# Causal attention with separate 64-wide queries and keys, scores in two banks each, values by halves, every batch written out

## The chip, the cores and the metric
One core of a Trainium2 chip (trn2) runs the whole program. TensorE (PE in the profile) multiplies, its weight loads are shown as PEld; VectorE (DVE), ScalarE (ACT) and GpSimd (POOL) work element by element, and SyncE (SP) issues transfers. The metric is the device time of one execution in microseconds.

## The reference, cut to what matters
The program is two layers of a small transformer with mixtures of experts, over 16 batches of 256 tokens, 128 wide. What is changed is the attention of the second layer (layer 1), with 16 heads, queries, keys and values 64 wide:

```python
Q = jnp.einsum('bmd,hdk->bhmk', x, P_q)
K = jnp.einsum('bmd,hdk->bhmk', x, P_k)
V = jnp.einsum('bmd,hdv->bhmv', x, P_v)
logits = jnp.einsum('bhmk,bhnk->bhmn', Q, K) * math.sqrt(D_K)
logits = jnp.where(causal[None, None], logits, -jnp.inf)
key_weights = jax.nn.softmax(logits, axis=-1)
o = jnp.einsum('bhmm,bhmv->bhmv', key_weights, V)
y = jnp.einsum('bhmv,hdv->bmd', o, P_o)
```

Each token's own softmax weight alone scales its own value. Beside the attention the same layer routes every token to two of 16 experts (a ranking of all tokens, a scatter of rows, the experts, a gather, and a weighted sum into the result).

## The kernel before
The program is written per engine, and each engine runs its list in order; semaphores tie the lists together. Layer 0 (up to some 770 us of the profile) and the experts of both layers aren't touched.

**Preparation.** After layer 0 the rows gathered from its experts are added up (L1020 on DVE, from gathers L436 on POOL), normalised into XN, and routed (L1634, L1646). Beside that PE turns the query, key and output weights (L1671) and multiplies, for each head, key by query weights with 64 rows each (L1679) into AH, a 128x128 matrix a head. ACT copies these.

**Steps.** Layer 1's attention works in groups of four heads, four groups g to a batch b, n = 4b + g from 0 to 63; I call such a group a step. For each one PE makes U = AH x (`keys`, L1702) into banks 0 and 1, ACT copies it (L711), and PE multiplies x by U: the early scores, first 128 queries against first 128 keys, for four heads at once into bank 2 (L1711) with the causal mask added by an identity matmul (L1712), and the late ones, the other 128 queries against 256 keys, into banks 3 and 4 (L1716, L1719). DVE takes the maxima (L1238, L1240), ACT exponentiates and sums (L719, L724), POOL multiplies with the identity to pick the diagonal (L510, L512), and DVE sums that (L1245). Per batch and half k of its tokens, one batch late, come: the values of all 16 heads into banks 5 and 6, from high and low fp32r parts in six matmuls of 512 columns (L1728), their weighing on DVE (L1258), transposes (L1734), ACT's copy (L734) and the output product (L1744) with its addition (L1264). x of the next batch is turned on PE (L1693) from a buffer xs that SP fills, and copied three times by DVE (L1228, L1229, L1231).

**Order.** It is written out by hand in a function `sequence` for each engine, called in loops of two batches at a time. In batches 0 to 2 DVE puts six pieces of the ranking of tokens after each pair of maxima. From step 12 on POOL issues three scatters a step (L427). After batch 8 (step 35, BEFORE = 9) the experts run by themselves on PE (L1755 to L1777). After them POOL gathers four rows in most steps (L436) and DVE combines them (L1020), twelve rows a batch in batches 9 to 12 and four in each later one. The loops address these with register values.

Of the kernel before, what the change touches and what calls it, by code (L numbers as in the profile page):

```python
# [15 lines left out]
F32 = mybir.dt.float32  # L16
# [19 lines left out]
w_turned w_turned_copied w_ordered pq_turned pq_copied pk_turned pk_copied a_made a_copied po_turned po_copied  # L36
# [11 lines left out]
def build(nc, A, out):  # L48
# [27 lines left out]
    with ExitStack() as ctx:  # L76
# [6 lines left out]
        xs_staged = [ctx.enter_context(nc.semaphore(f"xs_staged{p}")) for p in range(2)]  # L83
# [72 lines left out]
        with ExitStack() as early:  # L156
            praw = sb("praw", [P, HEADS, DK], F32, early)
            kraw = sb("kraw", [P, HEADS, DK], F32, early)
            oraw = sb("oraw", [P, HEADS, DV], F32, early)
            PqT = sb("PqT", [P, HEADS // 2, D], F32, early)  # L160
            PkT = sb("PkT", [P, HEADS // 2, D], F32, early)
# [28 lines left out]
        xH, xL = ([sb(f"x{n}{p}", [P, S], F32R) for p in range(2)] for n in ("H", "L"))  # L190
# [10 lines left out]
        O1T = sb("O1T", [P, HEADS // 2, P])  # L201
# [19 lines left out]
        def by_row(ap):  # L221

            return ap.rearrange("d (g r) -> d r g", g=GROUPS)

# [4 lines left out]
        def _(sp):  # L229
# [105 lines left out]
            sp.wait_ge(s["xn_ready"], 2 * NT)  # L335

            def stage1(b, p):

                if not isinstance(b, int):
                    sp.wait_ge(s["x1_ready"], b - 1)  # L340
                sp.dma_start(xs[p][:, :, :], XN[:, ds(2 * b, 2), :]).then_inc(xs_staged[p], 16)

            stage1(0, 0)
            stage1(1, 1)
            with sp.Fori(0, BEFORE // 2) as h:
                for p in range(2):
                    stage1(2 * h + p + 2, p)

# [31 lines left out]
            with sp.Fori(BEFORE // 2, B // 2 - 1) as h:  # L380
                for p in range(2):
                    stage1(2 * h + p + 2, p)

# [3 lines left out]
            for first_tile, end in zip([0] + ends, ends):  # L387
                sp.wait_ge(s["combined"], TOP * NT + TOP * end)
                if end == NT:

                    sp.wait_ge(s["y_added"], NT)
# [5 lines left out]
        def _(pool):  # L397
# [103 lines left out]
            for n in range(TOP * NT):  # L501
                gather(0, n)

# [11 lines left out]
            for n in range(4 * BEFORE):  # L515
# [3 lines left out]
                m = 3 * (n - 4 * RANKED)  # L519
                for m in range(max(m, 0), min(max(m + 3, 0), TOP * NT)):  # L520
# [3 lines left out]
            sent = 0  # L524
# [10 lines left out]
        def _(act):  # L535
# [156 lines left out]
            act.wait_ge(s["pq_turned"], 1)  # L692
            act.activation(PqT[:, :, :], ps_s.rearrange("p b (c d) -> p (b c) d", d=D), ACT.Copy).then_inc(s["pq_copied"], 1)
            act.wait_ge(s["pk_turned"], 1)
            act.activation(PkT[:, :, :], ps_t.rearrange("p b (c d) -> p (b c) d", d=D), ACT.Copy).then_inc(s["pk_copied"], 1)
            act.wait_ge(s["po_turned"], 1)
            act.activation(PoT[:, :, :], ps_m.rearrange("p b (c d) -> p (b c) d", d=D), ACT.Copy).then_inc(s["po_copied"], 1)
            act.wait_ge(s["a_made"], 1)
            act.activation(AH[:, :, :].rearrange("p (c a) d -> p a c d", a=2), ps[:, 0:4, :].rearrange("p (a b) (c d) -> p a (b c) d", a=2, d=D), ACT.Copy, scale=float(DK) ** 0.5).then_inc(s["a_copied"], 1)
            root(4)  # L700
            route(1)
# [4 lines left out]
            def copy_u(b, g):  # L706

                if not (isinstance(b, int) and b == 0 and g < 2):
                    act.wait_ge(s["s1_ready"], 4 * b + g - 1)
                act.wait_ge(s["u_ready"], 4 * b + g + 1)  # L710
                act.activation(U[g % 2][:, :, :], ps_s.rearrange("p b (c q) -> p (b c) q", c=2), ACT.Copy).then_inc(s["u_copied"], 1)  # L711

            def exps1(b, g, p):
                n, gp = 4 * b + g, g % 2
                if not (isinstance(b, int) and b == 0 and g < 2):
                    act.wait_ge(s["diag_masked"], 2 * n - 2)
                act.wait_ge(s["max0_ready"], n + 1)
                for i in range(4):
                    last = act.activation(EX0[gp][:, i, :], ps[:, 2, i * P:(i + 1) * P], ACT.Exp, bias=nm[gp][:, 0, i:i + 1],  # L719
# [3 lines left out]
                for i in range(4):  # L723
                    last = act.activation(EX1[gp][:, i, :], ps[:, 3 + i // 2, (i % 2) * S:(i % 2 + 1) * S], ACT.Exp, bias=nm[gp][:, 1, i:i + 1],  # L724
# [3 lines left out]
            def ahead(b, g):  # L728

                copy_u(b + (g + 2) // 4, (g + 2) % 4)  # L730

            def copy_o(b, k, dst=O1T[:, :, :], bank=5):
                act.wait_ge(s["o1_turned"], 2 * b + k + 1)
                act.activation(dst, ps[:, bank:bank + 2, :].rearrange("p b (c t) -> p (b c) t", t=P), ACT.Copy).then_inc(s["o1_copied"], 1)  # L734

            def sequence(b, p, last=False, prev=True):
# [1141 lines left out]
```

## Time and profile before

| | us |
|---|---|
| median of 3 runs | 1386.88 (1386.67 to 1389.07) |
| the profiled execution | 1388.93, its span 1387.1 |
| PE busy | 1255.3 (90%) |
| PE weight loads | 847.9 (61%) |
| DVE busy | 869.8 (63%) |
| ACT busy | 777.5 (56%) |
| POOL busy | 537.8 (39%) |
| PE's granted clock, mean | 0.909 of full speed |

The profile is one execution. Busy shares are averages over stages with different limits, so the prediction reads them stage by stage. In a row of a timeline the first number is the start in us from the span's start, the second how long it took; "x8" is the number of instructions in it, and the bracket says how long the engine sat idle before it and what ended that. The duration of a matmul includes the time in which its results run out of the array, so a matmul starts before the one ahead has ended. An fp32 matmul of the code shows as two instructions.

### The profile page before, as it was taken

The numbers are of one execution on the slowest core, as the hardware profiler recorded it, in microseconds if no ns is written. First come the engines' busy times: TensorE is split into PE (matmuls) and PEld (weight loads), VectorE is DVE, ScalarE is ACT, GpSimd is POOL, SyncE is SP. The second block draws the span as 40 slices with busy tenths as digits, with TensorE's granted clock in tenths as the row PEclk, the third lists the DMA queues.
The fourth block names the chain that finished last, engine by engine and source line by source line (L and its number), as shares of the span: only waits on it lengthen the run. The fifth ranks groups of instructions, "written<-read, shape, count | busy, mean of one in ns | idle before, by whom it ended". The sixth has DMA issues, their size and how long they took to land.

```text
span 1387.1 us, 24933 instructions
## 1 busy us (share of the span) xinstructions
PE 1255.3 (90%) x8613; PEld 847.9 (61%) x8613; DVE 869.8 (63%) x1339; ACT 777.5 (56%) x1826; POOL 537.8 (39%) x556
## 2 busy tenths in 40 slices
PE   3899999999999999999985676999999899999998
PEld 2555555557555557988733543666666776666666
DVE  6667777775687874222264478855665233899775
ACT  3677667665357774433442233677677323666674
POOL 5122331162026760000077112368776001777643
PEclk9589999897589999999955578999999999999999
DMA  5122331110112326767524000000001463112100
GB/s 162 55 108 109 128 141 49 48 47 32 39 53 89 108 87 176 204 201 201 153 69 98 21 8 1 8 20 33 34 31 55 122 173 104 33 33 63 38 8 23
DMA packets 131376, 109.73 MB, mean 79 GB/s; under 512 B 19504, under 2 KB 115296, under 8 KB 131296
## 3 DMA queue, kind: packets, MB, share of 16 engines
q1 hardware_dynamic: 119216, 81.12, 19.7%
q0 software_dynamic: 11072, 27.28, 6.0%
q8 instruction: 50, 0.82, 0.2%
q10 hardware_dynamic: 1008, 0.26, 0.1%
q14 instruction: 30, 0.25, 0.1%
HBM read 49.38 MB, written 31.46 MB: 58 GB/s over the span
## 4 chain that ended last, share of the span: by engine, by line
PE 56%; DVE 18%; issue 7%; SPq 7%; POOL 5%; DMA 3%; ACT 3%; DVEq 0%; POOLq 0%; ACTq 0%
PE ps L1439 8%; PE ps L1702 6%; PE ps L1424 5%; PE ps L1716 5%; PE ps L1404 4%; DVE negm L883 4%; DVE X L1020 3%; PE ps L1777 3%; POOL got L436 3%; PE ps L1744 3%; PE ps L1383 3%; PE ps L1764 3%; PE ps L1711 2%; PE ps L1728 2%; SPq L285 2%
## 5 line engine op out<-in xcount | busy, mean ns | idle before, releaser
L883 DVE TENSOR_REDUCE negm<-ps 128x4 f32<-128x1024 f32 x256 | 311.1, 1222 | 115.4 <-PE ps L1404 113.2
L591 ACT ACTIVATE probs<-ps 128x1024 f32<-128x1024 f32 x256 | 261.0, 1025 | 153.4 <-PE ps L1424 152.3
L436 POOL DMA_INDIRECT got<-yg,slot_from x128 | 121.8, 951 | 204.8 <-DMA yg<-ey 168.5
L1439 PE MATMUL ps<-probs,va 128*32 128x256 f32 x2048 | 186.9, 441 | 4.2 <-ACT probs L591 0.6
L510 POOL TENSOR_TENSOR DG<-EX,ident 128x512 f32<-128x512 f32 x64 | 82.7, 1293 | 251.0 <-ACT EX L719 248.0
L1424 PEld LDWEIGHTS ps<-rows 32*128 32x128 f32 x1024 | 86.8, 209 | 131.6 <-issue 104.3
L1424 PE MATMUL ps<-rows 32*128 32x256 f32 x1024 | 144.1, 363 | 7.0 <-DVE negm L883 5.9
L719 ACT ACTIVATE EX<-ps,nm 128x128 f32<-128x128 f32 x256 | 90.6, 368 | 90.5 <-DVE nm L1238 90.5
L1404 PE MATMUL ps<-rows 31*128 31x256 f32 x1024 | 122.0, 319 | 13.9 <-DVE negm L883 6.7
L1716 PE MATMUL ps<-U,xT 128*128 128x512 f32 x256 | 130.9, 607 | 3.2 <-ACT EX L724 3.2
L1702 PE MATMUL ps<-xT,AH 128*128 128x256 f32 x512 | 128.0, 395 | 5.3 <-DVE xL L1231 4.1
L724 ACT ACTIVATE EX<-ps,nm 128x256 f32<-128x256 f32 x256 | 118.5, 487 | 19.2 <-DVE nm L1240 18.3
L447 POOL CAST nat<-qk 128x512 fp32r<-128x512 f32 x32 | 19.6, 612 | 271.4 <-ACT qk L569 138.1
L602 ACT ACTIVATE eg<-ps,b1T 128x256 f32<-128x256 f32 x160 | 62.8, 475 | 87.4 <-PE ps L1587 87.3
L1702 PEld LDWEIGHTS ps<-xT,AH 128*128 128x128 f32 x512 | 97.7, 199 | 20.7 <-DVE xL L1231 5.1
L1404 PEld LDWEIGHTS ps<-rows 31*128 31x128 f32 x1024 | 89.9, 211 | 27.9 <-DVE negm L883 8.8
L1240 DVE TENSOR_REDUCE nm<-ps 128x4 f32<-128x1024 f32 x64 | 78.1, 1221 | 40.1 <-PE ps L1719 40.1
L1020 DVE SCALAR_TENSOR_TENSOR X<-got,tw,X 128x128 f32<-128x128 f32 (+1 forms) x128 | 68.4, 545 | 42.5 <-DMA got<-yg,slot_from 35.2
L512 POOL TENSOR_TENSOR DG<-EX,ident 128x512 f32<-128x512 f32 x64 | 82.9, 1296 | 29.9 <-ACT EX L724 24.4
L1598 PE MATMUL ps<-ew,eg 128*128 128x128 f32 x640 | 79.9, 278 | 2.4 <-DMA ew<-in_L_ffn_w_dram 2.2
L1439 PEld LDWEIGHTS ps<-probs,va 128*32 128x32 f32 x2048 | 43.4, 114 | 57.4 <-issue 39.8
L1598 PEld LDWEIGHTS ps<-ew,eg 128*128 128x128 f32 x640 | 74.6, 192 | 6.0 <-issue 3.6
(252 smaller groups left out, 2211.7 us busy)
## 6 DMA issues: line engine op xcount, KB each, us to landing
rows<-nat SPq DMA_DIRECT2D x96, 256.0 KB, 3.2
ew<-in_L_ffn_w_dram SPq DMA_DIRECT2D x80, 256.0 KB, 2.8
xg<-zeros POOLq DMA_DIRECT2D x20, 512.0 KB, 3.3
ex<-xg SPq DMA_DIRECT2D x40, 128.0 KB, 2.2
yg<-ey SPq DMA_DIRECT2D x40, 128.0 KB, 2.1
ex<-xg SPq DMA_DIRECT2D x16, 320.0 KB, 3.4
yg<-ey SPq DMA_DIRECT2D x16, 320.0 KB, 2.8
ew<-in_L_ffn_w_dram SPq DMA_DIRECT2D x32, 128.0 KB, 3.0
```

What stands on the lines that cost most here:

```text
L436: pool.indirect_dma_start(out=got[n % 8][:, :], out_offset=None, in_=yg[l], in_offset=bass.IndirectOffsetOnAxis(ap=slot_from[:, k, t:t + 1 ...
L591: act.activation(probs[:, u % 2, :, :], turned_at(n, u).rearrange("p b (g q) -> p (b g) q", g=2), ACT.Exp, scale=SCALE).then_inc(s["exp_do ...
L719: last = act.activation(EX0[gp][:, i, :], ps[:, 2, i * P:(i + 1) * P], ACT.Exp, bias=nm[gp][:, 0, i:i + 1], accum_out=den[p][:, 0, 4 * g + ...
L724: last = act.activation(EX1[gp][:, i, :], ps[:, 3 + i // 2, (i % 2) * S:(i % 2 + 1) * S], ACT.Exp, bias=nm[gp][:, 1, i:i + 1], accum_out=d ...
L883: dve.tensor_reduce(negm[n % 2][:, sq, :].rearrange("p (d r) -> p d r", d=2)[:, :, at:at + 2], plain_at(n, u).rearrange("p b (g k) -> p b ...
L1020: dve.scalar_tensor_tensor(out=x, in0=got[4 * parity + n][:, :], scalar=tw[:, k, ds(2 * h + t, 1)], in1=x, op0=ALU.mult, op1=ALU.add).then ...
L1404: last = pe.matmul(dst[:, di, dg * S:(dg + 1) * S], rows[j][r, 2 * c + dg, 0, sq * P:(sq + 1) * P], rows[j][r, 2 * c + dg, 1, :], start=Tr ...
L1424: last = pe.matmul(dst[:, di, dg * S:(dg + 1) * S], rows[j][r, 2 * c + dg, 1, kt * P:(kt + 1) * P], rows[j][r, 2 * c + dg, 0, :], start=Tr ...
L1439: last = pe.matmul(pv_at[32 * x:32 * x + 32, c * S:(c + 1) * S], va[j][:, kt].rearrange("p a b e -> p (a b e)")[:, at:at + 32], probs[:, u ...
L1598: last = pe.matmul(ps[:, 6 + p, k * D:(k + 1) * D], ex[p]["g"][:, f, k * P:(k + 1) * P], ex[p]["w2"][:, f, :], start=(f == 0), stop=(f == ...
L1702: last = pe.matmul(ps_s[:, i // 2, (i % 2) * S:(i % 2 + 1) * S], AH[:, 4 * g + i, :], xT[p][:, :], start=True, stop=True)
L1716: pe.matmul(ps[:, 3 + x, :], xT[p][:, P:2 * P], U[gp][:, 2 * x:2 * x + 2, :], start=True, stop=False)
```

## The change
The product AH is gone. PE makes queries and keys themselves, for two heads at a time, from the high and low fp32r parts of x and of the weights: three matmuls of 256 columns for each pair of heads, twelve a step, in place of four fp32 matmuls (eight records). ACT scales the query weights and rounds both to their high parts, POOL subtracts these to get the low parts, behind its last gather of layer 0; ACT and DVE wait for that ahead of routing. Scores are then products of 64 rows, head by head, with a head in the lower and one in the upper half of the rows, which go to banks 2 and 3 (early) and 4 and 5 (late); each bank has its mask. Values, weighing, transposes and their copy go in halves of 8 heads through bank 6, one half a step, five to seven steps behind the scores; the output product stays in bank 7. x is turned from XN itself and copied as fp32r high and low parts only, in three buffers. All 16 batches are written out without loops, in functions `cycle` in place of `sequence`. Gathers and combining after the experts come evenly, five in two steps. The ranking comes in three pieces after the early and three after the late maxima. The last four halves of values go to banks of their own at the end. Output rows are sent when both sums are complete.

```diff
-        AH = sb("AH", [P, HEADS, D])
+        PqH, PqL, PkH, PkL = (sb(f"P{n}", [P, HEADS * DK], F32R) for n in ("qH", "qL", "kH", "kL"))
...
-        xs = [sb(f"xs{a}", [P, QT, D]) for a in range(2)]
...
+            pool.wait_ge(s["p_high"], 1)
+            pool.tensor_tensor(PkL[:, :], flat(kraw), PkH[:, :].bitcast(F32), ALU.subtract).then_inc(s["p_low"], 1)
+            pool.wait_ge(s["p_high"], 2)
+            pool.tensor_tensor(PqL[:, :], flat(praw), PqH[:, :].bitcast(F32), ALU.subtract).then_inc(s["p_low"], 1)
...
-                if (n % 4 or n == 4 * BEFORE) if n < 4 * (BEFORE + 4) else n % 4 == 1:
-                    for m in range(sent, min(sent + 4, TOP * NT)):
-                        gather(1, m)
-                    sent = min(sent + 4, TOP * NT)
+                for m in range(fetched(n - CUT - 1), fetched(n - CUT)):
+                    gather(1, m)
...
+            act.wait_ge(s["p_loaded"], 64)
+            act.activation(flat(praw), flat(praw), ACT.Copy, scale=float(DK) ** 0.5).then_inc(s["pq_scaled"], 1)
+            act.activation(PkH[:, :], flat(kraw), ACT.Copy).then_inc(s["p_high"], 1)
+            act.wait_ge(s["pq_scaled"], 1)
+            act.activation(PqH[:, :], flat(praw), ACT.Copy).then_inc(s["p_high"], 1)
...
+            def cycle(n):
+                exps1(n)
+                if n >= 5 and n != CUT:
+                    copy_o(n - 5)
+                if n + 2 <= LAST:
+                    copy_u(n + 2)
...
+            def weigh(i, dst=O1[:, :], bank=6):
+                b, k, h = half_of(i)
+                dve.wait_ge(s["v1_ready"], i + 1)
+                dve.tensor_tensor(dst[:, 512 * h:512 * h + 512].rearrange("p (h v) -> p h v", v=DV), ps[:, bank, :].rearrange("p (h v) -> p h v", v=DV),
+                                  share[b % 2][:, k, 8 * h:8 * h + 8].unsqueeze(2).broadcast_to([P, 8, DV]), ALU.mult).then_inc(s["o1_ready"], 1)
...
+            def cycle(n, chain=iter(())):
+                b, g = n // 4, n % 4
+                max0(n)
+                for _ in range(3):
+                    next(chain, None)
+                if n >= 2:
+                    diagonal(n - 2)
+                if g == 1 and b >= 1:
+                    shares(b - 1)
+                if g == 0 and b >= 2:
+                    add_y(b - 2, 0)
+                if g == 2 and b >= 2:
+                    add_y(b - 2, 1)
+                max1(n)
+                for _ in range(3):
+                    next(chain, None)
+                if n >= 5 and n != CUT:
+                    weigh(n - 5)
+                if g == 0 and b + 1 < B:
+                    turn_l1(b + 1)
+                for m in range(fetched(n - CUT - 3), fetched(n - CUT - 2)):
+                    collect(m)
...
-            def keys(b, g, p):
+            def queries_keys(n):
+                b, g = n // 4, n % 4
                 pe.wait_ge(s["x1_copied"], b + 1)
-                if not isinstance(b, int) or 4 * b + g:
-                    pe.wait_ge(s["u_copied"], 4 * b + g)
-                for i in range(4):
-                    last = pe.matmul(ps_s[:, i // 2, (i % 2) * S:(i % 2 + 1) * S], AH[:, 4 * g + i, :], xT[p][:, :], start=True, stop=True)
+                if n:
+                    pe.wait_ge(s["u_copied"], n)
+                for t, (high, low) in enumerate(((PqH, PqL), (PkH, PkL))):
+                    for c in range(2):
+                        at = slice(P * (2 * g + c), P * (2 * g + c + 1))
+                        for i, (w, x) in enumerate(((low, xH), (high, xL), (high, xH))):
+                            last = pe.matmul(ps[:, t, c * S:(c + 1) * S], w[:, at], x[b % 3][:, :], start=(i == 0), stop=(i == 2))
                 last.then_inc(s["u_ready"], 1)
-            def scores1(b, g, p):
-                n, gp = 4 * b + g, g % 2
-                pe.wait_ge(s["u_copied"], 4 * b + g + 1)
-                if not (isinstance(n, int) and n == 0):
+            def early(n):
+                u = U[n % 2]
+                pe.wait_ge(s["u_copied"], n + 1)
+                if n:
                     pe.wait_ge(s["exp0_done"], n)
-                pe.matmul(ps[:, 2, :], xT[p][:, 0:P], U[gp][:, :, 0:P], start=True, stop=False)
-                pe.matmul(ps[:, 2, :], identb[:, :], tri0[:, :, :], start=False, stop=True).then_inc(s["s0_ready"], 1)
-                if not (isinstance(n, int) and n == 0):
+                for c in range(2):
+                    for r in range(2):
+                        h = slice(DK * r, DK * r + DK)
+                        pe.matmul(early_at(2 * c + r), u[h, c, 0:P], u[h, 2 + c, 0:P], start=(c == 0), stop=False)
+                for r in range(2):
+                    last = pe.matmul(ps[:, 2 + r, 0:S], identb[:, :], tri0[:, 0:2, :], start=False, stop=True)
+                last.then_inc(s["s0_ready"], 1)
+            def late(n):
+                u = U[n % 2]
+                if n:
                     pe.wait_ge(s["exp1_done"], n)
-                for x in range(2):
-                    pe.matmul(ps[:, 3 + x, :], xT[p][:, P:2 * P], U[gp][:, 2 * x:2 * x + 2, :], start=True, stop=False)
-                    late = ps[:, 3 + x, :].rearrange("p (i k) -> p i k", i=2)[:, :, P:2 * P]
-                    last = pe.matmul(late, identb[:, :], tri0[:, 0:2, :], start=False, stop=True)
+                for c in range(2):
+                    for r in range(2):
+                        h = slice(DK * r, DK * r + DK)
+                        pe.matmul(late_at(2 * c + r), u[h, c, P:2 * P], u[h, 2 + c, :], start=(c == 0), stop=False)
+                for r in range(2):
+                    masked = ps[:, 4 + r, :].rearrange("p (c k) -> p c k", c=2)[:, :, P:2 * P]
+                    last = pe.matmul(masked, identb[:, :], tri0[:, 0:2, :], start=False, stop=True)
                 last.then_inc(s["s1_ready"], 1)
...
+            def cycle(n):
+                b, g = n // 4, n % 4
+                early(n)
+                if n >= 6:
+                    turn_o(n - 6)
+                if n >= 7 and n != CUT:
+                    if n == CUT + 1:
+                        output1(CUT - 7)
+                    output1(n - 7)
+                late(n)
+                if n >= 5 and n != CUT:
+                    values1(n - 5)
+                if g == 0 and b + 1 < B:
+                    turn_x1(b + 1)
+                if n + 2 <= LAST:
+                    queries_keys(n + 2)
+                if n == 2:
+                    sums(1, ps[:, 6, 0:NT * E1], ps[:, 7, 0:NT * E1])
+                if n == 3:
+                    pe.wait_ge(s["sums_kept"], 2)
+                    pe.wait_ge(s["pv_low"], 1)
```

## Rows read from the trace of the kernel before

**Rows 1.** Busy time by stage: stretch, length, each engine's busy time (instructions), PE's clock, DMA.
```profile
809.00:914.00 105.00, 87.22 (x343) 53.62 (x342) 86.56 (x120) 56.69 (x215) 32.73 (x24) 0.92 0.01 5
914.00:1078.80 164.80, 162.69 (x778) 111.81 (x776) 100.08 (x126) 115.28 (x415) 123.40 (x112) 1.00 0.11 36
1170.00:1306.00 136.00, 128.27 (x580) 83.19 (x579) 120.65 (x146) 87.40 (x317) 94.99 (x88) 1.00 0.16 44
```

**Rows 2.** The chain that ended last, 969 to 998: start us, us, what.
```profile
969.02 1.39 PE ps L1728 x6
...
986.08 0.87 PE ps L1734 x8
986.95 0.86 PE ps L1711 x2
987.81 0.22 PE ps L1712
988.02 0.86 PE ps L1716 x2
988.88 0.11 PE ps L1719
...
989.96 1.79 PE ps L1744 x16
991.75 1.73 PE ps L1702 x8
...
996.49 1.39 PE ps L1728 x6
```

**Rows 3.** Timeline of DVE: the first maximum, and that of step 11 after the ranking.
```profile
809.26 0.69 DVE L1238 TENSOR_REDUCE nm<-ps 128x4 f32<-128x512 f32 x1 [8.48 <-PE ps L1712]
...
899.01 0.68 DVE L1238 TENSOR_REDUCE nm<-ps 128x4 f32<-128x512 f32 x1
```

**Rows 4.** Timeline of PE, two groups with the same number of rows.
```profile
1002.46 1.04 PE L1734 MATMUL ps<-ident,O 128*128 128x128 f32 x8
1003.33 1.03 PE L1702 MATMUL ps<-xT,AH 128*128 128x256 f32 x4
```

**Rows 5.** Timeline of PE, 756 to 765: 64-row operands.
```profile
761.12 2.06 PE L1679 MATMUL ps<-PqT,PkT 64*128 64x128 f32 x32
```

**Rows 6.** Timeline of PE in layer 0, where the number of rows changes.
```profile
263.20 0.40 PE L1404 MATMUL ps<-rows 31*128 31x256 f32 x4
263.56 0.44 PE L1454 MATMUL ps<-ident,o 128*128 128x128 f32 x2
```

**Rows 7.** Timeline of POOL in one step with scatters.
```profile
999.80 1.27 POOL L512 TENSOR_TENSOR DG<-EX,ident 128x512 f32<-128x512 f32 x1 [0.28 <-ACT EX L724]
1001.22 1.01 POOL L427 DMA_INDIRECT xg<-XN,slot_to  x1 [0.16 <-issue]
1002.54 0.96 POOL L427 DMA_INDIRECT xg<-XN,slot_to  x1 [0.30 <-issue]
1003.80 0.96 POOL L427 DMA_INDIRECT xg<-XN,slot_to  x1 [0.30 <-issue]
```

**Rows 8.** Timelines of POOL, DVE and PE between the layers and at the first keys.
```profile
768.97 0.94 POOL L436 DMA_INDIRECT got<-yg,slot_from  x1 [0.30 <-issue]
...
770.24 0.35 DVE L1020 SCALAR_TENSOR_TENSOR X<-got,tw,X 128x128 f32<-128x128 f32 x1 [0.51 <-DMA got<-yg,slot_from]
...
798.97 3.78 PE L1702 MATMUL ps<-xT,AH 128*128 128x256 f32 x8 [1.30 <-DVE xL L1231]
```

**Rows 9.** Timelines of DVE and POOL, 1219 to 1223.
```profile
1219.30 3.18 DVE L1020 SCALAR_TENSOR_TENSOR X<-got,tw,X 128x128 f32 x1
...
1221.05 1.28 POOL L512 TENSOR_TENSOR DG<-EX,ident 128x512 f32<-128x512 f32 x1
```

**Rows 10.** Timelines of ACT and DVE at the end.
```profile
1370.27 0.48 ACT L724 ACTIVATE EX<-ps,nm 128x256 f32<-128x256 f32 x1
...
1384.54 0.29 DVE L1264 TENSOR_TENSOR X<-ps,X 128x128 f32<-128x128 f32 x1 [1.43 <-PE ps L1744]
```

More of the change, by code:

```diff
@@ L200, in build @@
         O1 = sb("O1", [P, HEADS * DV])
-        O1T = sb("O1T", [P, HEADS // 2, P])
+        O1T = [sb(f"O1T{k}", [P, HEADS // 2, P]) for k in range(QT)]
         ps = ctx.enter_context(nc.psum_tensor("ps", [P, 8, 512], F32))
@@ L1722, in values1 @@
-            def values1(b, k, p, bank=5):
-                if bank == 5 and not (isinstance(b, int) and b == 0 and k == 0):
-                    pe.wait_ge(s["o1_copied"], 2 * b + k)
-                for x in range(2):
-                    for i, (x_part, v_part) in enumerate(((xL[p], PvH), (xH[p], PvL), (xH[p], PvH))):
-                        last = pe.matmul(ps[:, bank + x, :], x_part[:, k * P:(k + 1) * P], v_part[:, x * 512:(x + 1) * 512], start=(i == 0), stop=(i == 2))
-                last.then_inc(s["v1_ready"], 1)
@@ new lines, in values1, with turn_o @@
+            def values1(i, bank=6):
+                b, k, h = half_of(i)
+                p = b % 3
+                if bank == 6 and i:
+                    pe.wait_ge(s["o1_copied"], i)
+                for x, (x_part, v_part) in enumerate(((xL[p], PvH), (xH[p], PvL), (xH[p], PvH))):
+                    last = pe.matmul(ps[:, bank, :], x_part[:, k * P:(k + 1) * P], v_part[:, h * 512:(h + 1) * 512], start=(x == 0), stop=(x == 2))
+                last.then_inc(s["v1_ready"], 1)
+            def turn_o(i, src=O1[:, :], bank=6):
+                b, k, h = half_of(i)
+                pe.wait_ge(s["o1_ready"], i + 1)
+                for c in range(4):
+                    last = pe.transpose(ps[:, bank, c * P:(c + 1) * P], src[:, (4 * h + c) * P:(4 * h + c + 1) * P], ident[:, :])
+                last.then_inc(s["o1_turned"], 1)
@@ new lines, in output1 @@
+            def output1(i, bank=7):
+                b, k, h = half_of(i)
+                pe.wait_ge(s["o1_copied"], i + 1)
+                if h == 0 and bank == 7:
+                    pe.wait_ge(s["x1_copied"], min(b + 3 + k, B))
+                    if 2 * b + k:
+                        pe.wait_ge(s["y_added"], 2 * b + k)
+                for c in range(4 * h, 4 * h + 4):
+                    last = pe.matmul(ps[:, bank, 0:D], O1T[k][:, c, :], PoT[:, c, :], start=(c == 0), stop=(c == HEADS // 2 - 1))
+                if h:
+                    last.then_inc(s["y_ready"], 1)
@@ L1852, in _ @@
-            output1(B - 1, 0, O1T)
-            output1(B - 1, 1, U[1][:, :, :].rearrange("p i (c t) -> p (i c) t", t=P), bank=2)
+            values1(CUT - 5)
+            for n in range(CUT + 1, LAST + 1):
+                cycle(n)
+            turn_o(LAST - 5)
+            values1(LAST - 4, 0)
+            values1(LAST - 3, 1)
+            pe.wait_ge(s["exp0_done"], LAST + 1)
+            values1(LAST - 2, 2)
+            values1(LAST - 1, 3)
+            output1(LAST - 6)
+            turn_o(LAST - 4, O1[:, :], 0)
@@ L1857 @@
+            pe.wait_ge(s["exp1_done"], LAST + 1)
+            values1(LAST, 4)
+            output1(LAST - 5)
+            output1(LAST - 4)
+            for i, bank in enumerate((1, 2, 3, 4)):
+                turn_o(LAST - 3 + i, END_AT[i], bank)
+                if i % 2:
+                    for h in range(2):
+                        output1(LAST - 3 + i - 1 + h, 5 + i // 2)
 _INS = ["L0_attn_x", "L0_attn_Wq", "L0_attn_Wk", "L0_attn_Wv", "L0_ffn_ln1_w", "L0_ffn_ln1_b", "L0_ffn_ln2_w", "L0_ffn_ln2_b",
```

333 lines of the change are left out of this document (112 added, 221 removed).

## The prediction

> **What bounds the kernel now.** I read the busy time by stage first, then the chain that ended last, then the timelines of single engines. The change touches what runs after the first layer's gathers: the causal attention of layer 1, written as 64 steps of four heads (n = 0 to 63), cut in two by the layer-1 experts after step 35. From 914 to 1078.8 us there are 24 steps (batches 3 to 8); PE is busy 162.7 of the 164.8 us, ACT 115.3, POOL 123.4, DVE 100.1, with PE's clock at its full 2.4 GHz (1.00) [rows 1]. The chain of waits runs on PE there and repeats every 27.5 us a batch, 6.87 a step [rows 2]. So this stage is worth what PE's work is worth, until another engine's own sum is reached: ACT 115.3/24 = 4.8 us a step, DVE 4.2, POOL see below. The other two stages differ. From 809 to 899 us DVE is bound: it works through the ranking of the tokens between the maxima of steps 0 to 10 [rows 3]. From 1170 to 1306 us DVE is busy 120.7 of 136 us beside the combining of gathered rows [rows 1]. The expert stage (1077 to 1169) isn't changed.
>
> **PE's step, added up before.** Start to start: keys L1702, eight records of 256 columns, 1.73 us; early scores 0.86 and their mask 0.21 (L1711, L1712); late scores 2 x 0.86 and masks 2 x 0.11 (L1716, L1719); and per batch two of values (6 x 0.232 = 1.39), of transposes L1734 (0.87) and of output L1744 (1.79), halved for a step: 0.70, 0.44, 0.90 [rows 2]. Sum 6.8, with the turning of x about the 6.87 seen.
>
> **PE's step after.** (a) Queries and keys: 12 single-pass fp32r matmuls of 256 columns with a weight load each, in place of 8 records. fp32r at 512 columns takes 0.232 [rows 2]. Halved that is 0.116, so 1.39; a bound below is the 0.112 at which L1744 takes a new load and 128 fp32 columns (1.79/16), 1.34; a bound above keeps the 0.019 beyond 512 columns at 2.4 GHz (0.213) whole, 12 x 0.126 = 1.51. I take 1.39. (b) Scores with 64 rows: L1679 is the one place with 64-row operands, alternating halves of the array and banks. Its 32 matmuls of 128 columns span 2.06 us, less 0.27 for one alone 0.058 each, half of the 0.112 of full rows [rows 5]: the halves work side by side. Early scores are then 8 x 0.056 = 0.45, late ones, with 256 columns at half of 0.216, 0.86; above, one unpaired round more in each, +0.33. The masks stay at 0.21 and 0.22. (c) Values 0.70, transposes 0.44, output 0.90, turning x 0.05: the same work in smaller pieces. (d) New: the array goes from 128 rows to 64 and back twice a step. Where the row count changes, at L1404 to L1454, the next group starts only 0.04 before the end of the last (263.60 to 263.56) and its two transposes take 0.44 [rows 6]; with equal rows L1702 starts 0.17 before the end of L1734 (1003.50 to 1003.33) [rows 4], and two transposes would be 2 x 0.109 + 0.17 = 0.39. That is 0.13 + 0.05, say 0.2 a change and 0.8 a step; below, 0 where the wait lies in a wait for ACT anyhow. The Trainium skill, "TensorEngine Tiling (Array Packing)", Key Properties, says that changing the tiling mode drains the engine, which speaks against this change. By that rule the step is as summed here, without it 0.8 less; the trace agrees with the rule. Sum: 1.39 + 0.45 + 0.21 + 0.86 + 0.22 + 0.70 + 0.44 + 0.90 + 0.05 + 0.8 = 6.0, up to 6.5 with the upper ends. I take 6.1. So PE wins some 0.75 us a step, not the 1.6 that the halved scores and cheaper keys suggest.
>
> **Who is next.** POOL, between steps 12 and 33, issues three scatters a step beside two masked products of 1.27: 2 x 1.27 + 0.15 + 1.32 + 1.26 + 1.26 less the last one's gap 0.3, plus 0.03 between, is 6.28 us [rows 7]; before, PE hid this by 0.6. That floor is now above PE's 6.0. After the experts it issues 2.5 gathers a step: 2.55 + 0.15 + 2.5 x 1.26 = 5.85. ACT: 4.8, with the same copies, its output copies in halves; each half pays the fixed part once more, 0.1 at most. DVE loses one copy of x (0.33 a batch) and pays a fixed part of some 0.1 more for values in halves.
>
> **By stage, against the profiled execution (1388.93, its span 1387.1).**
> 1. The split of the query and key weights puts two 128x1024 subtractions on POOL behind its last gather (768.97) [rows 8]; at twice a 128x512 product (1.27) they are 2.5 us each, to 775. The removed 56 transposes and products on PE lay in PE's idle time and give nothing. ACT and DVE wait for the subtractions ahead of routing, at 778 and 783, which costs nothing. But DVE is at its last combining operations then (770.24 to 772), the chain to the normalised rows. At 1219.30 such an operation (0.35 at 770.24) took 3.18, past the end of POOL's product at 1222.33 [rows 8, 9]. So DVE stands until 775 and has the last 1.1 us still to do: +3.8, bounds 0 and +5. By the Trainium skill, "SBUF — State Buffer", Who interferes with whom, a VectorE instruction with two SBUF inputs and a GpSimd one that reads SBUF exclude each other for a whole instruction; by that rule this term is +3.8, without it 0. The trace agrees.
> 2. First step: one DVE copy less, two times 12 fp32r matmuls (an estimate of 2.8 us each, PE being at half its clock) for twice 8 fp32 records (3.8 [rows 8]): -2.4.
> 3. Steps 0 to 10, 809.26 to 899.01, 89.7 us [rows 3], DVE bound. The ranking is the same, six pieces a step. Some 4 us of DVE's idle time go with earlier scores, 1 with the copies; against it, PE with less to do may be granted 1.2 GHz more often (0.92 on average here [rows 1]). -3, bounds -8 and +5.
> 4. Step 11 to the experts, 899 to 1078.8, 179.8 us for 25 steps. After: 21.3 scatter steps at 6.4 (POOL's 6.28 and a little), 3.7 at 6.1, and 1.8 at the end because PE, early with its keys, waits for the last exponentials before the experts: 160.7. -19.1. Bounds: 21.3 x 6.28 + 3.7 x 5.3 = 153, and 25 x 6.8 + 2 = 172.
> 5. Experts: none; 0.7 for the values and their weighing moved behind them. Loads of tokens are still issued some 5 us ahead.
> 6. Steps 36 to 63, 1168.6 to 1368.9, 200.3 us, 7.15 a step. After: gathers and combining spread evenly, ten a batch. DVE's own sum is 4.2 + 2.5 x 0.4 = 5.2, but combining operations meet POOL's products (2.5 of each 6 us) as in [rows 9]; if half of them lose 2.5 us, 6.5. I take 6.5 for 25.6 steps and 6.1 for 2.4: 181. -19.3. Bounds 5.9 (POOL) and 7.2.
> 7. Tail. The last exponential ends at 1370.8, the last addition of y at 1384.8: 14.0 us [rows 10]. After: product 1.3, diagonal 1.2, shares 0.6, four weighings of 512 columns 2.6, transposes 0.5, copy 0.6, output 1.0, addition 0.3, four handovers 0.4: 8.5, with PE at 1.2 GHz 9.4. -4.6.
> Sum: +3.8 - 2.4 - 3 - 19.1 + 0.7 - 19.3 - 4.6 = -43.9, so 1345.0 for an execution like the profiled one. That one lies 2.05 above the median of the runs (1386.88); the forecast is 1343.
>
> **New waits.** DVE puts its combining behind the maxima; max0 of the next step is queued behind it, and ACT's exponentials wait for that. PE puts the late scores behind transposes and output of older steps; these wait for DVE's weighing, which is queued behind the late maximum of the step before. Going round that loop (weighing 0.65, transposes 0.44, output 0.9, late scores 1.3, maximum 1.2 and handovers) is under 5 us, below PE's 6.1.
>
> **Rivals.**
> A, changes of row count cost nothing: PE 5.3, ACT 5, then POOL rules both long stages: 4 gives 153, 6 gives 25.6 x 5.9 + 2.4 x 5.3 = 164. That is -8 and -17 more: about 1320. For it: part of the change can lie inside waits for ACT; against it [rows 6]. 0.12.
> B, DVE and POOL lock each other after the experts: 7.2 a step, and PE at 6.5 to 6.7 before them: +18 and +7, about 1368. For it [rows 9]; against it, combining is spread now and an engine that falls behind shifts its phase. 0.15.
> C, slower than before: the halves of the array don't run side by side once two matmuls add into the same columns of a bank with a mask behind them (L1679 wrote each result once, without adding). PE's scores then cost 1.3 more, the step 7.4: 4 becomes 187, 6 becomes 207, and with terms 1, 2, 5 and 7 the sum is 3.8 - 2.4 + 7 + 0.7 + 7 - 4.6 = +11.5, about 1398. It decides from a PE step of 7.3 us on, since (7.3 - 6.45) x 53 steps eats the 44. 0.08.
> D, the change frees PE but dependences keep the step near 7.2, within 0.2% of the time before: 0.03.
>
> **How the numbers follow.** Forecast 0.62, A 0.12, B 0.15, C 0.08, D 0.03. The range 1318 to 1372 takes in A and B and the bounds of terms 1, 3, 4 and 6 added in part; what lies outside is C, D and a little of each side. Faster by over 0.2% 0.89, within 0.2% (2.8 us, about what can be told from no change here) 0.03, slower 0.08.
>
> **What would show it.** Start to start of a step on PE near 6.1 to 6.5, with gaps of 0.2 at each change between 64 and 128 rows and paired records in the score groups; POOL without idle time in steps 12 to 33; ACT waiting less than 1 us a step; a combining operation or two of about 5 us at 770; combining operations over 1 us after the experts. If score groups take twice their sum, C holds; if PE has no gaps at the changes, A. The forecast is wrong if the step is bound by a loop I summed too short, or if PE drops to 1.2 GHz within the long stages.

## The result and the profile after

The changed kernel takes **1320.6 us** (median of four runs, 1314.4 to 1325.8) beside 1386.9 before: a ratio of 0.952, with a 95% interval of 0.947 to 0.957. The forecast was 1343 us, range 1318 to 1372. The profiled execution is one of 1316.6 us, with a span of 1314.9.

Busy time by stage, in the same view as [rows 1]; the first line goes from the first early maximum to that of step 10 (before, that is the 899.01 of [rows 3]: step 10 and not 11, counted from 0), the second on to that of step 35, the third from that of step 36 to that of step 63:

```profile
803.17:879.30 76.13, 57.26 (x388) 42.93 (x389) 68.62 (x107) 44.20 (x172) 24.82 (x19) 0.88 0.00 1
879.30:1031.12 151.82, 147.00 (x1190) 123.03 (x1188) 111.25 (x137) 120.99 (x452) 125.06 (x114) 1.00 0.09 29
1131.40:1294.80 163.40, 159.86 (x1287) 132.61 (x1286) 154.73 (x212) 131.51 (x487) 130.23 (x118) 1.00 0.14 37
```

PE is busy in nearly all of the second stage, as before. In the third DVE is busy 154.7 of 163.4 us, PE 159.9: two engines are now at their limit. The chain that ended last shows one whole step of PE; it answers to [rows 2]:

```profile
905.99 1.40 PE ps L1692 x12
907.39 0.65 PE ps L1704 x8
908.03 0.32 PE ps L1706 x2
908.36 0.44 PE ps L1736 x4
908.79 0.89 PE ps L1748 x8
909.69 1.06 PE ps L1717 x8
910.75 0.33 PE ps L1720 x2
911.08 0.69 PE ps L1729 x3
911.77 0.12 PE ps L1692
```

905.99 to 911.77 is **5.78 us a step instead of 6.87**. From the maxima of the steps I take a table of stages, in us; it serves for every experiment below. "To first" is from the last gather of layer 0 to the first early maximum, "end" from the early maximum of step 63 to the last event. The kernels marked with b are built on the one before. more_changes, rank_six_together, before_in_threes and before_small_products ran once each, the others four to six times; a stage is read from one profile.

| kernel | to first | 0-11 | 11-35 | 35-36, experts | 36-63 | end |
|---|---|---|---|---|---|---|
| before | 40.3 | 96.4 | 164.8 | 99.5 | 195.8 | 21.3 |
| after | 41.7 | 81.9 | 146.0 | 100.2 | 163.4 | 20.0 |
| after_again | 41.7 | 82.4 | 145.9 | 100.5 | 163.3 | 20.1 |
| full_rows | 38.5 | 85.2 | 157.0 | 101.6 | 176.8 | 21.0 |
| one_product | 36.9 | 81.0 | 139.6 | 104.0 | 162.7 | 20.1 |
| small_pool | 39.7 | 79.3 | 140.3 | 101.1 | 158.2 | 20.4 |
| more_changes | 39.8 | 88.7 | 154.0 | 101.8 | 176.7 | 20.9 |
| rank_six_together | 41.7 | 92.4 | 146.0 | 100.5 | 163.4 | 20.3 |
| before_in_threes (b) | 40.2 | 86.2 | 164.7 | 99.5 | 195.7 | 21.4 |
| before_small_products (b) | 40.2 | 91.4 | 164.8 | 99.5 | 184.2 | 19.2 |
| subtract_on_dve | 42.2 | 83.1 | 146.0 | 100.8 | 163.7 | 20.1 |
| three_edits | 34.5 | 82.7 | 140.3 | 106.8 | 163.4 | 20.0 |
| four_edits | 33.5 | 83.0 | 142.1 | 101.0 | 163.5 | 20.3 |
| addition_back | 33.5 | 83.1 | 142.2 | 101.0 | 163.8 | 19.4 |

The two profiled executions differ by 72.3 us. The stages of the table make 64.8 of it. The other 7.5 lie ahead of the last gather, 761.45 after and 768.97 before [rows 8], in layer 0, where the code is the same. There PE's granted clock differs from run to run, as the windows of 60 to 120 us show for before, after and before_in_threes, in this order:

```profile
60.00:120.00 60.00, 58.51 (x550) 32.98 (x548) 40.95 (x49) 44.14 (x67) 13.69 (x19) 0.85 0.32 120
```
```profile
60.00:120.00 60.00, 57.46 (x605) 33.18 (x598) 46.19 (x58) 47.56 (x72) 16.10 (x23) 1.00 0.35 129
```
```profile
60.00:120.00 60.00, 59.43 (x444) 33.15 (x440) 32.76 (x40) 35.91 (x53) 10.34 (x16) 0.63 0.25 94
```

The clock was 0.85, 1.00 and 0.63, and in the last case the last gather came at 781.30. So totals scatter (the kernel before gave 1375 to 1400 us beside after_again), while the stages of after and after_again agree within 0.5 us. The experiments are read by stage.

One column needs care. Up to the first maximum PE mostly runs at 1.2 GHz, but not in every profile, and then "to first" changes without a change of code. From the turning of x to the first maximum, the same instructions in after and in small_pool:

```profile
792.67:803.17 10.50, 8.22 (x38) 6.73 (x38) 2.85 (x5) 2.68 (x3) 0.00 (x0) 0.50 0.01 2
```
```profile
801.42:809.93 8.51, 6.23 (x38) 5.13 (x38) 2.85 (x5) 2.62 (x3) 0.00 (x0) 0.71 0.01 2
```

That is 2.0 us by the clock alone, 0.50 or 0.71. It explains the 39.7 and 39.8 of small_pool and more_changes. Routing, ahead of it, took 19.1 us in after (0.50) and 17.9 in four_edits (0.60).

### The profile page after: what moved, and what is told of

Same layout as the page of the kernel before. It is cut to its first block, busy times and chain, and to the rows that moved or that the text cites. A ratio compares the mean times of both kernels' runs of the same rounds, so it can differ in the third digit from the quotient of the medians.

```text
span 1314.9 us, 26374 instructions
## 1 busy us (share of the span) xinstructions
PE 1171.5 (89%) x9525; PEld 851.7 (65%) x9525; DVE 865.5 (66%) x1355; ACT 776.6 (59%) x1856; POOL 542.5 (41%) x558
## 4 chain that ended last, share of the span: by engine, by line
PE 50%; DVE 23%; issue 9%; SPq 7%; POOL 5%; DMA 3%; ACT 3%; DVEq 0%; POOLq 0%; ACTq 0%
PE ps L1436 8%; PE ps L1421 5%; PE ps L1401 4%; DVE negm L871 4%; PE ps L1692 3%; PE ps L1782 3%; POOL got L433 3%; PE ps L1380 3%; PE ps L1769 3%; DVE num L1237 3%; PE ps L1748 3%; DVE nm L1231 2%; PE ps L1717 2%; DVE X L1273 2%; SPq L302 2%
## 5 line engine op out<-in xcount | busy, mean ns | idle before, releaser
L1436 PE MATMUL ps<-probs,va 128*32 128x256 f32 x2048 | 181.4, 429 | 4.7 <-ACT probs L588 1.0
L1421 PEld LDWEIGHTS ps<-rows 32*128 32x128 f32 x1024 | 84.5, 203 | 127.5 <-issue 101.8
L1421 PE MATMUL ps<-rows 32*128 32x256 f32 x1024 | 140.8, 356 | 7.0 <-DVE negm L871 5.9
L1717 PE MATMUL ps<-U 64*128 64x256 f32 x512 | 75.3, 414 | 10.4 <-ACT EX L724 10.3
L1436 PEld LDWEIGHTS ps<-probs,va 128*32 128x32 f32 x2048 | 42.9, 113 | 56.4 <-issue 38.5
L1237 DVE TENSOR_REDUCE num<-DG 128x8 f32<-128x1024 f32 x64 | 77.3, 1208 | 0.3
L1584 PE MATMUL ps<-exT,ew 128*128 128x256 f32 x320 | 75.8, 380 | 1.5 <-DVE exT L973 1.5
L424 POOL DMA_INDIRECT xg<-YN,slot_to x64 | 62.4, 975 | 20.0 <-issue 18.2
```

Of the source, the lines that this page charges most:

```text
L1237: dve.tensor_reduce(num[n // 4 % 2][:, :, 4 * g:4 * g + 4], DG[n % 2][:, :, :, :], AX.X, ALU.add).then_inc(s["diag_summed"], 1)
L1421: last = pe.matmul(dst[:, di, dg * S:(dg + 1) * S], rows[j][r, 2 * c + dg, 1, kt * P:(kt + 1) * P], rows[j][r, 2 * c + dg, 0, :], start=Tr ...
L1436: last = pe.matmul(pv_at[32 * x:32 * x + 32, c * S:(c + 1) * S], va[j][:, kt].rearrange("p a b e -> p (a b e)")[:, at:at + 32], probs[:, u ...
L1717: pe.matmul(late_at(2 * c + r), u[h, c, P:2 * P], u[h, 2 + c, :], start=(c == 0), stop=False)
```

## The experiments

**What PE's step is made of.** Scores with operands of all rows:

```diff
-pe.matmul(early_at(2 * c + r), u[h, c, 0:P], u[h, 2 + c, 0:P], ...)
+pe.matmul(early_at(2 * c + r), u[:, c, 0:P], u[:, 2 + c, 0:P], ...)
```
(and the late ones likewise)

> Changed against the kernel after: the scores are taken with operands of all 128 rows instead of 64, so no two matmuls share the array and PE changes its row count nowhere in a step (the scores are then those of two heads added). Theory (PE's step of 5.80 us = work + 0.62 for row changes, halves side by side): 5.80 - 0.62 + 0.45 + 0.86 = 6.49 us a step; steps 11 to 35 +10 us, 36 to 63 +12, steps 0 to 11 (DVE's) unchanged: 20 to 24 us slower. Rival (the halves save nothing beyond what the row changes cost): within 3 us of the kernel after.

1346.8 us. Steps 11 to 35 went up by 11.0, 36 to 63 by 13.4. Steps 0 to 11 took 3.3 more, where none was expected: they aren't DVE's alone. The chain of this kernel:

```profile
905.24 1.41 PE ps L1692 x12
906.65 0.89 PE ps L1704 x8
907.54 0.22 PE ps L1706 x2
```

Early scores 0.89 instead of 0.65, but their mask 0.22 instead of 0.32: with no change of the row count the 0.1 behind the scores is gone. The step is 6.54 us, 6.49 were worked out. The halves do run side by side, and after the row changes they are still worth 0.7 us a step. Next, one pair of changes more:

```diff
 for c in range(2):
     ... late scores of c ...
+    if c == 0:
+        turn_o(n - 6)
```

> Changed: PE's transposes stand between the two halves of the late scores, so the row count changes six times a step instead of four; same matmuls. Theory (a pair of changes, to 64 rows and back, costs 0.31 us): steps 11 to 20, PE's, from 52.55 to 55.3 us; steps 20 to 33, GpSimd's, within 1 of 80.3; steps 36 to 63, DVE's at 6.05, now PE's at 6.11, +1.5 us. Rival (changes cost nothing, the gaps seen are waits): all within 0.5 us.

Steps 11 to 20 took 57.8 instead of 52.55 us, 0.58 a step where 0.31 was expected. The chain:

```profile
904.95 0.63 PE ps L1717 x4
905.58 0.59 PE ps L1738 x4
906.17 0.63 PE ps L1717 x4
906.80 0.32 PE ps L1722 x2
```

The late scores take 2 x 0.63 = 1.26 instead of 1.06, the transposes 0.59 instead of 0.44. So a pair of changes costs 0.20 going to 64 rows and 0.15 coming back, 0.35. In the same chain the keys behind take 1.46 and 1.64 instead of 1.40, which is most of what is left of the 0.58; what holds them wasn't traced. Steps 36 to 63 missed by far more: +13.3 us instead of +1.5, 6.55 a step, and steps 20 to 33 took 3.1 more instead of at most 1. The edit also moves the transposes behind the output product and the second half of the late scores, so new waits can arise; the 0.35 is read from the records of the groups and the stages don't measure it. That changes cost nothing (rival A of the prediction) is refuted.

**Who is next behind PE.** Four matmuls for queries and keys instead of twelve:

```diff
-for i, (w, x) in enumerate(((low, xH), (high, xL), (high, xH))):
+for w, x in ((high, xH),):
```

> Changed: queries and keys from the high parts alone, 4 matmuls a step instead of 12 (less exact). PE's step falls from 5.80 to 4.87 us. Theory (PE no longer sets most steps: POOL's scatters do from step 20 on, DVE with POOL does after the experts): steps 11 to 35 0 to -3 us, 36 to 63 0 to -2, in all less than 6 us faster. Rival (PE still sets them): 51 steps x 0.93 = 47 us faster.

1328.7 us. PE's work is 0.93 us a step shorter, and the 64 steps and the experts get 4.2 us from it: steps 36 to 63 gained 0.7; steps 11 to 35 gained 6.4, twice the bound named, but 3.7 of it came back ahead of the experts, which wait for the last scatter. Taken together (11 to 36) it is 2.7. PE at the first expert, in the kernel after and then in this one:

```profile
1037.19 0.76 PE L1760 MATMUL ps<-ident,ex 128*128 128x128 f32 x5 [2.40 <-ACT U L708]
```
```profile
1051.46 1.30 PE L1760 MATMUL ps<-ident,ex 128*128 128x128 f32 x5 [5.09 <-DMA ex<-xg]
```

Ahead of the steps it gained another 4.9 us: 3.4 with the fewer matmuls of the first step (10.5 to 7.1 at the same clock of 0.50), which the expectation had left out, and 1.4 in routing, with the clock at 0.56. Then GpSimd:

```diff
-pool.tensor_tensor(DG[p][:, 0], EX0[p][:, :, :], eye, ALU.mult)
+pool.tensor_tensor(DG[p][:, 0, 0:w], EX0[p][:, 0:w, :], eye, ALU.mult)   # w = 1 from step 2 on
```
(and the late product likewise)

> Changed: GpSimd's masked products cover one head of four (from step 2 on), so the sums of the diagonals are wrong; nothing else. GpSimd's step with scatters falls from 6.26 to about 4.4 us and its two products from 2.5 to about 0.8. Theory: the steps fall to PE's 5.80: 11 to 35 -6 us, 36 to 63 -7; combining operations take 0.4 us each; in steps 0 to 11 the ranking's operations no longer stand behind products, -8; in all about 21 us faster. Rival (those steps are bound by a loop of waits that GpSimd is not in): under 5 us.

Steps 11 to 35 fell by 5.7 and 36 to 63 by 5.2, to 5.85 us a step, PE's own; steps 0 to 11 by only 2.7, not 8. The groups of DVE by line between 1150 and 1246 us, for the kernel after and then for this one (count, busy us and mean ns, idle time ahead and what ended it):

```profile
L1273 DVE SCALAR_TENSOR_TENSOR X<-got,tw,X 128x128 f32<-128x128 f32 x40 | 33.2, 853 | 1.6
...
L1231 DVE TENSOR_REDUCE nm<-ps 128x4 f32<-128x1024 f32 x16 | 19.5, 1217 | 0.6 <-PE ps L1720 0.5
L1237 DVE TENSOR_REDUCE num<-DG 128x8 f32<-128x1024 f32 x16 | 19.3, 1204 | 0.0
```
```profile
L1232 DVE TENSOR_REDUCE nm<-ps 128x4 f32<-128x1024 f32 x17 | 20.8, 1225 | 9.4 <-PE ps L1721 9.2
...
L1274 DVE SCALAR_TENSOR_TENSOR X<-got,tw,X 128x128 f32<-128x128 f32 x40 | 14.4, 385 | 1.6
```

A combining operation takes 853 ns on average beside the full products and 385 beside the small ones, 18.8 us for 40 of them. Only part comes out of the time: DVE then waits 9.4 us for PE's late scores. The smaller products also shorten GpSimd's own list, but that list held nobody up in the kernel after: DVE's diagonal sums, which wait for the products, have 0.0 us of idle time ahead (L1237), and ACT isn't seen waiting for GpSimd between 1131 and 1295 us. The Trainium skill, "SBUF — State Buffer", Who interferes with whom, says that DVE and GpSimd share a port pair under an exclusive lock; both groups agree. The same edit in the kernel before:

> The kernel before, with GpSimd's masked products over one head of four from step 2 on (sums of the diagonals wrong), nothing else. Theory (in the kernel before, ranking and combining stood behind those products): steps 0 to 11 fall from 96.4 to about 86 us, steps 36 to 63 from 195.8 towards PE's 27 x 6.87 = 185.5, steps 11 to 35 stay at 164.8. Rival (GpSimd held nothing up): each within 3 us of the kernel before.

Steps 36 to 63 fell by 11.7 (10.3 expected), 0 to 11 by 5.0, half of what was expected; 11 to 35 stayed. In the kernel before, then, 0.43 us a step after the experts was due to this, in the kernel after 0.19.

**The ranking.** Steps 0 to 11 gained 14.5 us where I had forecast 3 to step 10. The change also moved three of the six ranking pieces of a step from behind the late maximum to ahead of it. Back together:

```diff
 max0(n)
-for _ in range(3): next(chain, None)
 ... diagonal, shares, additions ...
 max1(n)
-for _ in range(3): next(chain, None)
+for _ in range(6): next(chain, None)
```

> Changed: DVE takes the six pieces of ranking of a step together behind the late maximum, as the kernel before did, instead of three behind each maximum. Theory (the placing in threes lets fewer SBUF operations of the ranking meet GpSimd's products, which is where 8 of the unforecast 11.5 us of steps 0 to 11 came from): steps 0 to 11 take 88 to 90 us instead of 81.9. Rival (they came from DVE's smaller work and from scores that are ready earlier): 81 to 83.

Steps 0 to 11 take 92.4 us, 10.4 more, and nothing else moves. The timeline of DVE and of GpSimd in this kernel, and then of the kernel after:

```profile
845.81 1.22 DVE L1231 TENSOR_REDUCE nm<-ps 128x4 f32<-128x1024 f32 x1
846.94 1.05 DVE L1089 COPY TA<-total 128x512 f32<-128x512 f32 x1
...
849.60 1.15 DVE L1094 COPY TB<-TA 128x64 f32<-128x64 f32 x1
...
846.45 1.27 POOL L511 TENSOR_TENSOR DG<-EX,ident 128x512 f32<-128x512 f32 x1 [8.39 <-ACT EX L719]
849.07 1.62 POOL L513 TENSOR_TENSOR DG<-EX,ident 128x512 f32<-128x512 f32 x1 [1.36 <-ACT EX L724]
```
```profile
830.25 0.42 DVE L1089 COPY TA<-total 128x512 f32<-128x512 f32 x1
...
832.26 0.20 DVE L1094 COPY TB<-TA 128x64 f32<-128x64 f32 x1
...
834.16 1.21 DVE L1231 TENSOR_REDUCE nm<-ps 128x4 f32<-128x1024 f32 x1
...
834.38 1.26 POOL L511 TENSOR_TENSOR DG<-EX,ident 128x512 f32<-128x512 f32 x1 [7.21 <-DVE num L1237]
```

Six together fall on the products that the exponentials have just released: the copies take 1.05 and 1.15 us instead of 0.42 and 0.20. In threes, the product falls on a maximum out of PSUM, which takes its usual 1.21. Busy and idle time to step 10, in the windows of this kernel:

```profile
812.60:899.18 86.58, 59.22 (x388) 43.79 (x389) 73.98 (x108) 44.30 (x173) 26.04 (x19) 0.84 0.00 1
```

DVE is busy 74.0 instead of 68.6 us for one record more, and idle 12.6 instead of 7.5. So half of the 10.4 is held operations and half is waiting, since with nothing between the maxima DVE waits for the late scores. The split alone, in the kernel before:

```diff
 def maxima(b, g, rank=lambda: None):
     ... early maximum ...
+    rank()
     ... late maximum ...
```

> The kernel before, with the six ranking pieces of a step split: three between the early and the late maximum, three behind the late one. Theory (the split alone is worth about what putting the pieces back together cost the kernel after, 10 us): steps 0 to 11 from 96.4 to 86 to 88 us, everything else as before. Rival (it needs the rest of the change, since in the kernel before the late scores follow the early ones at once): less than 3 us.

Steps 0 to 11: 86.2 us instead of 96.4, all other stages unmoved. Ten of the 64.8 us have nothing to do with queries, keys, rows or banks, and a few changed lines bring them.

**Towards a better version.** First the subtractions, and the order of the first step:

```diff
-pool.tensor_tensor(PkL[:, :], flat(kraw), PkH[:, :].bitcast(F32), ALU.subtract)   # and PqL
 layer_norm(4, X, XN, "xn_ready", 2 * NT, 3 * NT)
+dve.tensor_tensor(PkL[:, :], flat(kraw), PkH[:, :].bitcast(F32), ALU.subtract)    # and PqL
 ...
 queries_keys(0)
-queries_keys(1)                    # now behind late(0)
```

> Changed: the two subtractions that split the query and key weights go from GpSimd to DVE, behind the last normalised rows, and in the first step PE makes the second group's queries and keys behind the first group's scores. Theory: the two last combining operations take 0.4 us instead of 4.96, so everything from there on comes 4.3 us earlier; the first maximum comes another 2.7 earlier; steps and stages behind unchanged: 7 us faster. Rival: DVE's subtractions (1.2 us each) delay routing by 2.5, and the first maximum's lead is lost in the first steps: 2 us faster.

1327.8 us, 42.2 to the first maximum instead of 41.7: nothing won. The order of the first step gave its 2.9 (the turning of x to the first maximum, 10.5 to 7.6), the subtractions lost 3.4. DVE and ACT of this kernel:

```profile
771.90 0.35 DVE L1004 SCALAR_TENSOR_TENSOR X<-got,tw,X 128x128 f32<-128x128 f32 x1 [0.94 <-DMA got<-yg,slot_from]
...
784.14 1.22 DVE L1209 TENSOR_TENSOR PqL<-praw,PqH 128x1024 fp32r<-128x1024 f32 x1
...
785.39 1.58 ACT L677 ACTIVATE rT<-ps 128x512 f32<-128x512 f32 x3 [11.17 <-DVE PqL L1209]
```

The combining is no longer held (0.35), but ACT's first copy for routing may not overwrite the raw weights before they are subtracted, and that is now at 785.39, 16 us behind the last gather instead of 12. So the subtractions belong ahead of DVE's last four combining operations, where it waits for gathers anyway. With scatters spread as well:

```diff
-for m in range(max(3 * k, 0), min(max(3 * k + 3, 0), TOP * NT)):
+for m in range(max(-(-11 * k // 4), 0), min(max(-(-11 * (k + 1) // 4), 0), TOP * NT)):
```

> Changed: the two subtractions of the weights on DVE, ahead of its last four combining operations of layer 0, where it waits for gathers; the second group's queries and keys behind the first group's scores; scatters at 2.75 a step instead of 3. Theory: from the last gather of layer 0 to the turning of x 27.9 us instead of 31.2; from there to the first maximum 7.6 instead of 10.5; steps 11 to 36 3 us less, since GpSimd's sum per step falls to 6.06; the rest unchanged: 9 us faster than the kernel after, stage by stage. Rival (the subtractions hold gathers or the last normalised rows up, and the experts wait for the later last scatter): under 3 us.

To the first maximum 34.5, 7.2 better. The subtractions gave 3.3 of it (ACT's first copy for routing comes 8.8 us behind the last gather instead of 12.1) and the order of the first step 2.9; 1.0 is PE's clock in routing, 0.59 instead of 0.50, and no merit of the edits. The scatters: steps 11 to 35 won 5.7 and the experts came 6.5 later, a loss of 0.8. What counts is when the last scatter is out, and spreading them moves it back. So GpSimd has to be given less, not the same later:

```diff
+if on_dve(n):    # every other step from 12 to 32; the product is GpSimd's no more
+    then(dve.tensor_tensor(DG[n % 2][:, 1], EX1[n % 2][:, :, P:2 * P], eye, ALU.mult))
 # tail: values1(LAST - 4, 0) ahead of turn_o(LAST - 5); add_y(B - 2, 0) behind the last shares
```

> Changed against the kernel after: the two subtractions of the weights on DVE among its last combining operations; the second group's queries and keys behind the first group's scores; in steps 12 to 33, every other step's late masked product on DVE instead of GpSimd (GpSimd's sum 6.26 to 5.63 us on average, below PE's 5.80); in the tail the values of the last batch ahead of older transposes, and an addition of y behind the last shares. Theory: from the last gather of layer 0 to the first maximum 34.5 us instead of 41.7, steps 0 to 11 +0.8, steps 11 to 36 from 246.3 to 242, steps 36 to 63 unchanged, the end 1.5 earlier: 12 us faster than the kernel after. Rival (DVE's product and its waits hold the maxima up, and the experts wait for something other than the last scatter): 7 us or less.

Beside it ran the kernel after, as it is:

> The kernel after, unchanged, beside the next one on the same chip. Steps 0 to 11, 11 to 35, 36 to 63 within 0.5 us of 81.9, 146.0 and 163.4; what differs from run to run lies in layer 0, whose stretch before the first gather took between 679 and 706 us so far.

Its stages came back within 0.5 us, its median was 1326.5 us. The four edits took 1313.4. Steps 11 to 36 took 243.1 instead of 246.3; the end grew by 0.3 where I expected -1.5. PE's timeline there:

```profile
1304.75 2.02 PE L1761 MATMUL ps<-PoT,O1T 128*128 128x128 f32 x16 [0.92 <-DVE X L1274]
```

The outputs wait for the addition that I had moved: it frees their bank.

> The version with four edits, with the addition of y back ahead of the last diagonals, where the kernel after has it. Theory (that addition frees the bank that PE's next outputs are written to, so moving it back cost 0.9 us at 1304; apart from it the end is PE's own queue of values, transposes and outputs): from the last early maximum to the end 19.4 us, 0.9 less than with four edits and 0.6 less than in the kernel after; all other stages as with four edits. Rival (the end is set by the shares and what follows them): 20.3 us.

The end: 19.4, as expected. By stages this version needs 542.8 us from the last gather, 10.5 less than the kernel after (553.3). About 2.0 of that is PE's clock ahead of the first maximum (routing 1.3, the first step 0.7, as in the two windows above), so 8.5 is the edits' own, beside the 12 forecast for them. Its totals (median 1317.1, a ratio of 0.951 with an interval of 0.946 to 0.956) don't settle this beside four_edits (0.948, 0.942 to 0.953): layer 0 scatters by more than the 0.9 us between them.

## Why the prediction was right, and where it was not

The sign, the order of size and PE's step held; the sum was 21 us short (-43.9 against -64.8 in the stages). That the measured 1320.6 still lies in the range, near its lower end, is in part luck: about 10 us of it come from the place of the ranking, which the prediction had put at nothing.

- **PE's step.** Queries and keys 1.39 (measured 1.40), early scores 0.45 + 0.2 (0.65), late 0.86 + 0.2 (1.06), values 0.70 (0.69), transposes 0.44, output 0.90 (0.89). Missed: the change back to 128 rows, 0.11 here and not 0.2, so 0.62 a step instead of 0.8, and I took 6.1 for a sum of 6.0. Measured 5.8. The Trainium skill, "TensorEngine Tiling (Array Packing)", Key Properties, has the engine drain at a change of mode; the 0.20 and 0.11 to 0.15 agree with a cost at each change.
- **Terms 1 and 2**, +3.8 and -2.4, make +1.4; measured 40.3 to 41.7, +1.4. That the sum hits is luck: to the turning of x it was 28.0 to 31.2, +3.2, from there to the first maximum 12.3 to 10.5, -1.8. The last two combining operations did stand behind the two subtractions:

```profile
762.71 4.96 DVE L1008 SCALAR_TENSOR_TENSOR X<-got,tw,X 128x128 f32<-128x128 f32 x2 [0.50 <-DMA got<-yg,slot_from]
...
764.70 2.35 POOL L503 TENSOR_TENSOR PqL<-praw,PqH 128x1024 fp32r<-128x1024 f32 x1
```

- **Term 3**, -3 for steps 0 to 10: -13.6, outside its bound of -8. The step that failed is "the ranking is the same, six pieces a step": it is the same work in another place, and the place was worth 10. I had the lock in [rows 9] and used it for term 6, but not here.
- **Terms 4 and 5**, -19.1 and +0.7: steps 10 to 35 gave -19.7 and the stretch over the experts +0.8. The size is right, the way there only in part: I had every scatter step at GpSimd's 6.28 (its terms add up to 6.26). Steps 11 to 20 ran at PE's 5.84 (52.55/9), while GpSimd fell behind, and only those from 20 to 33 at 6.18 (80.30/13).
- **Term 6**, -19.3, 6.5 a step: -32.4, 6.05. PE's 0.3 a step is one part. The other is the lock, which I put at 0.4 above PE's step; small_pool shows 0.19. The hold itself was nearly as forecast: 2.5 operations of 853 instead of 385 ns are 1.2 us a step, where I had 1.3. But DVE pays part of that out of time in which it would wait for PE.
- **Term 7**, -4.6 for the tail. Measured as I had counted it, from the end of the last exponential to that of the last addition, it took 12.8 us beside 14.0 before: -1.2 (-1.3 in the table's last column). I had summed the path of the last item, 8.5 us. What ends last is PE's queue: the values lie five steps back and the outputs seven, so that five groups of values, six of transposes and seven of outputs remain. In the chain of the kernel after, from 1298.44 to 1312.24, PE holds all but 1.3 us:

```profile
1299.10 2.76 PE ps L1729 x12
...
1303.88 1.78 PE ps L1748 x16
...
1307.00 2.05 PE ps L1748 x16
...
1310.18 2.06 PE ps L1748 x16
```

Part of the term was in the clock as well. In the kernel before PE had been idle for 4.1 us ahead of its last transposes, and its granted clock was 0.50 from 1376 to 1380 us; in the kernel after it is 1.00 to the end. The chain of the kernel before:

```profile
1376.24 3.67 PE ps L1734 x16
1379.92 4.60 PE ps L1744 x32
```

At the durations of [rows 2] these take 1.74 and 3.58, so that about 3 us of the tail before are the lower clock. Without it the tail after would be the longer one.

- **Rivals.** A's time (1320) came out, its cause did not: row changes do cost. B (lock at 7.2 a step) was too dear, C is refuted by full_rows, D by the steps of 5.8 and 6.05 us. The clock, my reason for caution in term 3, stayed about the same there (0.88 after, 0.90 before for steps 0 to 10).
- **Left open**: where the remaining 4 us of steps 0 to 11 come from (one copy of x less, values in halves, scores that are ready earlier, PE's shorter step); I didn't take these apart. That PE has a share there is seen in full_rows and more_changes, which lengthen PE's step alone and lose 3.3 and 6.8 us. Why the clock in layer 0 differs between runs wasn't tried.

## What to carry over

Sum the bounding engine's step from rows, and after it the next engine's over the whole stage: here eight of PE's twelve matmuls for queries and keys were worth only 4 us over all 64 steps once GpSimd and DVE were level with PE. Where DVE and GpSimd both work on SBUF, the place of an operation between the maxima can weigh as much as a rewritten matmul, so reorder first and measure that alone. Work that is put off by some steps has to be paid at the end, and a transfer that others wait for counts by its last piece. Before a gain in a stage is put down to an edit, compare PE's granted clock there too.

## What the runs showed of the hardware

- One pass of fp32r over 256 columns takes 0.117 us (1.40 for twelve), half of the 0.232 for 512, each with weights of its own: that rate holds at half the length.
- A change from 128 to 64 rows costs 0.20 us and the way back 0.11 to 0.15, in chains in which PE follows itself without a wait.
- The lock also holds a plain fp32 copy between SBUF buffers: 1.05 us instead of 0.42. Reductions of an SBUF buffer (1.21 us) and out of PSUM weren't held.
- A waiting DVE operation lost to two GpSimd subtractions in a row: 4.96 us for two combining operations of 0.35.
- PE's granted clock between 60 and 120 us was 0.63 to 1.00 for the same code, and layer 0's last gather came at 761.45 us in one profile and at 781.30 in another. From the turning of x to the first maximum the same instructions took 10.50 us at 0.50 and 8.51 at 0.71.
